# Attention mask matmuls with f32r operands in place of bf16 ones

**Trace summary.** The page is one execution under the profiler, slowest core; times in us unless marked ns, Lnnn a source line. Parts: engine busy times, 40 slices in busy tenths (PEclk is TensorE's granted clock), DMA queues, the critical chain, the costliest instruction groups (busy, mean ns, idle before and its releaser), DMA issues.

```text
span 323.6 us, 6326 instructions
## 1 busy us (share of the span) xinstructions
PE 299.5 (93%) x2224; PEld 237.9 (74%) x2240; DVE 230.0 (71%) x534; ACT 146.9 (45%) x297; POOL 168.2 (52%) x251
## 2 busy tenths in 40 slices
PE   7999899999989999999989999999999999999860
PEld 3867557576667666677788888888888888888650
DVE  4567766878787877859676496684966759677775
ACT  3633364544646555568433433635335352254200
POOL 4950165854536445474362574716546274583754
PEclk9999999999999999999999999999999999999995
DMA  6767594041323110000514050240603205042111
GB/s 187 232 204 235 172 354 141 3 131 32 105 28 93 55 48 7 2 5 5 194 47 151 2 192 4 59 140 4 195 2 110 87 4 195 2 148 81 34 32 32
DMA packets 27540, 30.38 MB, mean 94 GB/s; under 512 B 3026, under 2 KB 18998, under 8 KB 27510
## 3 DMA queue, kind: packets, MB, share of 16 engines
q1 hardware_dynamic: 27012, 29.75, 29.1%
q10 hardware_dynamic: 498, 0.23, 0.3%
HBM read 22.27 MB, written 7.50 MB: 92 GB/s over the span
## 4 chain that ended last, share of the span: by engine, by line
PE 67%; DVE 11%; issue 9%; POOL 8%; ACT 2%; DMA 1%; POOLq 0%; ACTq 0%; DVEq 0%
PE banks L1316 19%; PE banks L1363 11%; PE banks L1246 7%; POOL silu_w L610 5%; PE banks L1273 4%; PE banks L1244 4%; PE banks L1255 4%; DVE m_neg L854 3%; PE banks L1259 2%; PE banks L1299 2%; PE banks L1217 2%; PE banks L1277 2%; PE banks L1203 1%; DMA w_in<-in_L_attn_Wq_dram 1%; PE banks L1186 1%
## 5 line engine op out<-in xcount | busy, mean ns | idle before, releaser
L1316 PE MATMUL banks<-f_hi,up_gate 128*128 128x512 f32 x256 | 97.1, 417 | 2.5 <-DVE hid_w L1043 2.0
L854 DVE TENSOR_REDUCE m_neg<-banks 128x2 f32<-128x512 f32 (+1 forms) x96 | 64.5, 687 | 25.6 <-PE banks L1246 24.5
L610 POOL TENSOR_TENSOR silu_w<-silu,wb_sb 128x512 f32<-128x512 f32 x48 | 62.3, 1311 | 20.7 <-ACT silu L763 15.7
L763 ACT ACTIVATE silu<-banks,gate_b 128x512 f32<-128x512 f32 x64 | 43.6, 684 | 46.3 <-PE banks L1316 29.7
L669 ACT ACTIVATE probs<-banks 128x1024 f32<-128x1024 f32 x64 | 48.4, 808 | 34.2 <-PE banks L1255 34.2
L1043 DVE SCALAR_TENSOR_TENSOR hid_w<-banks,b_cols,silu_w 128x512 f32<-128x512 f32 x48 | 35.8, 746 | 36.2 <-POOL silu_w L610 34.0
L1316 PEld LDWEIGHTS banks<-f_hi,up_gate 128*128 128x128 f32 x256 | 48.2, 188 | 13.0 <-DVE hid_w L1043 4.2
L1363 PEld LDWEIGHTS banks<-down_w,hid_w 128*128 128x128 f32 x384 | 50.1, 191 | 5.7 <-DVE hid_w L1043 1.7
L1363 PE MATMUL banks<-down_w,hid_w 128*128 128x128 f32 x384 | 50.8, 275 | 1.3 <-DVE hid_w L1043 1.3
L1316 PE MATMUL banks<-f_lo,up_gate 128*128 128x512 f32 x128 | 50.0, 391 | 0.0
L540 POOL TENSOR_TENSOR step<-step 1x1 f32<-1x1 f32 x64 | 11.7, 183 | 67.6 <-ACT probs L669 67.6
(11 more groups left out here) (175 smaller groups left out, 477.4 us busy)
## 6 DMA issues: line engine op xcount, KB each, us to landing
wb_sb<-w_rows SPq DMA_DIRECT2D x48, 256.0 KB, 4.5
q_st<-qk_rows SPq DMA_DIRECT2D x8, 384.0 KB
k_st<-qk_rows SPq DMA_DIRECT2D x32, 96.0 KB
x_sb<-in_L_attn_x_dram SPq DMA_DIRECT2D x4, 256.0 KB, 4.2
qk_rows<-qk_parts SPq DMA_DIRECT2D x2, 512.0 KB, 3.2
qk_rows<-qk_parts SPq DMA_DIRECT2D x1, 1024.0 KB, 4.6
qk_rows<-xb_sb SPq DMA_DIRECT2D x1, 1024.0 KB, 4.8
qk_rows<-x SPq DMA_DIRECT2D x1, 1024.0 KB, 5.2
```

Source lines behind the costliest of these rows:

```text
L610: pool.tensor_tensor(silu_w[e % 2][:], silu[e % 2][:], wb_sb[s % 2][:, e, :], ALU.mult).then_inc(silu_w_done, 1)
L763: act.activation(silu[u % 2][:], gate_bank[u % 2], ACT.Silu, bias=gate_b[:, weights_of(u):weights_of(u) + 1]).then_inc(silu_done, 1)
L854: dve.tensor_reduce(dst, max_bank[k % 2].rearrange("p (h k) -> p h k", h=heads), AX.X, ALU.max, negate=True).then_inc(max_done, 1)
L1316: last = pe.matmul(bank, w, f[s % NF][:], start=(k == 0), stop=(k == 2))
```

**Old kernel.**

| what | before |
|---|---|
| time, median of 3 runs | 326.01 us (325.94 to 326.34) |
| profiled execution: its own time | 325.63 us |
| profiled execution: span | 323.6 us |
| granted TensorE clock, mean | 0.99 |
| TensorE matmul busy | 299.5 us, 93% |
| TensorE weight load busy | 237.9 us, 74% |
| VectorE busy | 230.0 us, 71% |
| GpSimd busy | 168.2 us, 52% |
| ScalarE busy | 146.9 us, 45% |
| TensorE's share of the chain that ended last | 67% |
| mask matmuls' share of that chain (line 1244) | 4% |

**Reference program.**

```python
B, S, D = (8, 256, 128); H = 16; HD = D // H
scores = einsum('bhqd,bhkd->bhqk', q, k) / sqrt(HD)
scores = scores - slopes[None, :, None, None] * positions[None, None, None, :]
causal = tril(ones((s, s), dtype=bool))
scores = where(causal, scores, -1000000000.0)
attn = softmax(scores, axis=-1)
out = einsum('bhqk,bhkd->bhqd', attn, v)
```

**Modification.** A second copy of the identity and of the mask is made, in f32r, and the mask matmul takes these two. The bf16 identity stays for the matmuls that only keep TensorE busy; their bf16 mask tile now keeps the zeros of its first memset. One more cast is made, and those who wait for the casts wait for three.

```diff
+        ident_r = sb("ident_r", [P, P], F32R)
+        causal_r = sb("causal_r", [P, 4, P], F32R)
...
             dve.tensor_copy(ident_bf[:], ident[:]).then_inc(cast_done, 1)
             dve.wait_ge(causal_loaded, 16)
-            dve.tensor_copy(causal_bf[:], causal[:].rearrange("p (o d) -> p o d", o=1).broadcast_to((P, 4, P))).then_inc(cast_done, 1)
+            dve.tensor_copy(ident_r[:], ident[:]).then_inc(cast_done, 1)
+            dve.tensor_copy(causal_r[:], causal[:].rearrange("p (o d) -> p o d", o=1).broadcast_to((P, 4, P))).then_inc(cast_done, 1)
...
-                dve.wait_ge(cast_done, 2)
+                dve.wait_ge(cast_done, 3)
...
-                pe.matmul(bank.rearrange("p (h k) -> p h k", h=heads)[:, :, width - P:width], ident_bf[:], causal_bf[:, 0:heads, :],
+                pe.matmul(bank.rearrange("p (h k) -> p h k", h=heads)[:, :, width - P:width], ident_r[:], causal_r[:, 0:heads, :],
                           start=True, stop=False, skip_group_check=True)
...
-            pe.wait_ge(cast_done, 2)
+            pe.wait_ge(cast_done, 3)
             pe.wait_ge(xlo_done, NG)
             keep_warm(WARM_STACK, ident_bf[:], 2)
```

**Outcome.** Run time went up by 1.4%.

The kernel after the change takes 330.75 us (330.2 to 330.98, 4 runs) against 326.14 us (325.94 to 326.34, 4 runs) before, in runs that stand side by side: a ratio of 1.0141, 95% interval 1.0129 to 1.0153, or 4.6 us more. The profiled execution took 330.61 us with a span of 328.4 us; the granted TensorE clock is 0.99 as before.

The account below looks back on a forecast made before the run. TensorE was taken to limit the attention stage; exposed mask loads of 2.6, 0.8 and 2.2 us sum to at most 5.6 us, about half swallowed by waits, leaving 2.8 us: 328.8 us predicted, between 326.2 and 331.2 us.

Parts of the forecast that it names:

- The columns cost the same: Mask matmuls of the attention stage: their columns were expected to cost the same in f32r as in bf16, adding nothing.
- Behind the product with V: Masks directly after the product with V: the longer identity load is exposed, 26 times 0.1 us, 2.6 us.
- Behind the exponent's scores: Masks after the short score matmuls for the exponent: load follows load, perhaps 0.06 us each, 14 times, 0.8 us.
- the wait for VectorE: Masks that start after TensorE waited for VectorE: load exposed 22 times, up to 0.1 us each, 2.2 us.
- the discount: Attention stage: waits for other engines should swallow about half of at most 5.6 us exposed load, leaving 2.8 us.
- The extra cast: One more cast on VectorE ahead of the first maxima: a few tenths of a microsecond, once.
- The way to the other side: Mask/score pairs: removing 192 bf16-f32r crossings at 0.02 us each would give about 324.5 us; chance for faster 0.13.

**Why the prediction was right, and which steps of it were wrong.**

**The direction was right, and for its reason.** The prediction said that the f32r identity takes about 0.1 us longer to load than the bf16 one, that this shows only where the load can't run under the matmul before it, and that the time rises. Measured: the load went from 97 to 189 ns, the kernel from 326.14 to 330.75 us. This longer load is the main cause. With the casts kept and only the mask matmuls put back to bf16, the kernel took 326.50 us against 326.22 us before. With all 96 mask matmuls in f32r, and the mask's f32r copy made by another operation on VectorE, it took 330.11 us, so the mask matmuls carry 3.6 us. That it is the load: with the mask kept in bf16 and its identity cut to 127 columns, the load grew by 39 ns, the stretch from the product with V to the end of the scores behind it by 36 ns, and the time by 0.7 us. In the trace after the change the pair of mask and scores grew by nearly what the end of the load moved, seen from the end of the matmul ahead: 0.09 us later and 0.10 us longer behind the product with V, 0.03 and 0.04 us behind the exponent's scores. The Trainium skill ("TensorE: Matmul & The Clock Gate", section "Weight-path perf modes — Fast Weight Load (FWL) and DoubleRow") says that the fast load is on when there are 128 weights and the type isn't FP32; the trace agrees that bf16 with 128 columns is the shortest of the three loads, but at 127 columns it measured 136 ns, far from the 189 ns of f32r.

**The columns cost the same, as said.** A pair of mask and scores behind another pair took 0.37 us before and 0.36 us after, with the load hidden under the 512 columns ahead of it. The exception is six pairs with masks of 512 columns that wait for VectorE. They rose from 0.46 or 0.47 to 0.53 or 0.54 us, because VectorE lets the f32r load start only 0.20 us before the scores ahead end, for example at 59.42 us against 59.62 us.

**Behind the product with V: the size per place was right.** The prediction took 26 times 0.1 us, 2.6 us. The trace shows 0.10 us at each, 2.7 us in all. There the load starts only 0.20 us after the small loads before it, in both kernels, 0.07 us before the last small matmul ends (112.65 against 112.72 us after the change), so almost all of it is exposed. The Trainium skill ("TensorEngine Tiling (Array Packing)", section "Key Properties") states that changing the tiling mode drains TensorE; the 0.20 us of idleness where 32-column tiles end and a full-width mask begins is in keeping with that, though no run here changes the mode alone. With f32r in these 26 places alone the kernel took 328.34 us, 2.1 us over the kernel before.

**Behind the exponent's scores: 0.04 us each, where the prediction took 0.06 us.** The stretch went from 0.36 to 0.40 us for the narrow masks and from 0.47 to 0.51 us for the wide ones, 0.7 us over 15 places (the prediction: 0.8 us over 14). With f32r everywhere but behind the product with V the kernel took 327.71 us, 1.65 us over the kernel before; this holds these places, the masks that wait for VectorE and the opening.

**The steps that failed are the wait for VectorE and the discount.** The prediction summed the exposed loads to at most 5.6 us (2.6 behind the product with V, 0.8 behind the exponent's scores, 2.2 behind 22 waits for VectorE) and then let waits for other engines swallow half, for 2.8 us. The change cost 4.6 us. The first two terms came nearly whole, 2.7 and 0.7 us. The third was too large: the 22 that the profile lists for the mask's line are 19 loads and 3 matmuls of the same places, and most of these loads had been released in time to run under the matmul ahead. Their 19 stretches grew by 0.6 us in all, and 0.3 us of that also shows with the casts alone. The halving has no counterpart in the trace. Over all 96 pairs the stretches sum to 42.68 us before and 47.43 us after, 4.8 us, as much as the two profiled executions' spans differ (323.6 and 328.4 us); 0.4 us of it is the first pair, which waits longer for its keys. TensorE sets the pace of the attention stage: the five batches between the first and the sixth output projection grew from 74.09 to 76.67 us. Waits did swallow something, but little: with f32r in the 26 places behind the product with V alone, 1.8 us of the 2.7 us reached the end, and two waits for VectorE were 0.4 us shorter. On a stage where TensorE is busy nearly all the time, half was too much to take off, and the rows of the kernel before gave no ground for that number.

**The extra cast: a few tenths was about right at the end, not in the trace.** The copy of the mask on VectorE took 4.01 us in place of 0.69 us. With the casts alone the kernel was 0.3 us slower by the medians and 0.5 us by the ratio (0.1 to 0.85 us), so most of that delay was lost in other waits. The forecast of 328.8 us is the 2.8 us alone, without these tenths.

**The way to the other side didn't come.** The prediction allowed 324.5 us if going between bf16 and f32r had a price that the change removes (192 times 0.02 us taken off and its own 2.8 us for the loads added give 325.0 us). A pair behind another pair took as long in one type as in two, so no such price is seen.

**What stays open.** By the runs, 3.6 us belong to the mask matmuls and about 0.5 us to the casts; their sum, 4.1 us, is 0.5 us short of the 4.6 us, within the intervals (1.0129 to 1.0153, and 1.0099 to 1.0141 for the kernel with all masks in f32r and the mask's copy made by another operation). In the profiled executions the first score matmul started at 22.79 us after the change and 21.90 us before, but also at 22.72 us in the all-bf16 kernel with 127 columns, so that part of the 1.9 us by which the first output projection came later can't be put down to the change. Why the bf16 load of 128 columns starts later than the other two under the matmul ahead is not shown.

**What to carry to other kernels.**

A small matmul's type can matter through its weight load and not through its columns: look at what stands directly before it. In this kernel the longer load was free behind a matmul of 512 columns, where nothing held it back, and cost its full difference behind 32-column tiles. When comparing two loads, compare when they end and not how long they take: the longer one may start earlier. Where an engine is busy nearly all the time, count exposed costs on it in full, or take off only what a row shows as slack. An added operation on another engine should be checked against what runs beside it, as the next section shows.

**What the runs showed of the hardware that I had not expected.**

VectorE's copy of the mask into f32r was held up while GpSimd filled a tile. The opening's timeline after the change (DVE is VectorE, POOL GpSimd):

```profile
16.25 0.50 DVE L844 CAST ident_r<-ident 128x128 fp32r<-128x128 f32 x1
...
16.67 4.01 DVE L845 CAST causal_r<-causal 128x512 fp32r<-128x512 f32 x1
16.72 3.54 POOL L527 MEMSET k_st<- 128x4096 f32 x1
```

With a two-input operation for the mask and f32r only behind the product with V, the casts came a little earlier and ahead of the memset, which held nothing up:

```profile
16.04 0.67 DVE L846 TENSOR_TENSOR causal_r<-causal 128x512 fp32r<-128x512 f32 x1
16.09 3.53 POOL L527 MEMSET k_st<- 128x4096 f32 x1
16.64 1.21 DVE L1003 TENSOR_TENSOR up_gate<-up_w,up_gate 128x1024 fp32r<-128x1024 f32 x1
```

The two-input operations of 512 and 1,024 elements ran beside the same memset in 0.67 and 1.21 us. With the same operation and all masks in f32r, the small copy ahead of it met the memset, took 3.70 us, and held up what stood behind it. The Trainium skill ("SBUF — State Buffer", section "SBUF: two separate sides") says that the port pair which VectorE and GpSimd share is an exclusive lock held for a whole instruction, and that a VectorE operation with two inputs in SBUF meets it only against a GpSimd operation that reads SBUF. Both agree here: the two held copies end 0.42 and 0.08 us after the memset (20.68 behind 20.26 us, 20.02 behind 19.94 us), and a memset reads nothing, so the two-input operations ran on. Which of the two engines takes the lock can't be read from the starts of the records: both held copies begin 0.05 to 0.11 us before the memset.

The other surprises are in the loads. One of 127 bf16 columns took 136 ns, between the 97 ns of 128 columns and the 189 ns of f32r. And the shortest load is the one that starts last: behind the exponent's scores the load of 128 bf16 columns starts 0.16 us before they end, those of 127 bf16 columns and of f32r 0.22 to 0.23 us.
